# Layer 1 of a two-layer gated cross-attention kernel: four one-bank score slots instead of three, and three one-bank slots for the row maximum instead of two two-bank ones

## The chip, the cores and the metric

One Trainium2 chip, one of its cores. The metric is the device time of one execution in microseconds (us); lower is better. Durations of single instructions come from one profiled execution.

## The reference, cut to what matters

Two decoder layers, each a gated cross-attention and a gated feed-forward, on `x` of shape 16 x 256 x 128 with a context of 16 x 1601 x 128. Sixteen heads of width 8. Only the attention of layer 1 is touched by the change:

```
q = layernorm(x) @ Wq.T;  k = ctx @ Wk.T;  v = ctx @ Wv.T        # 16 heads of 8
scores = einsum('nqhd,nkhd->nhqk', q, k)                         # 256 x 1601 for each of 16 heads
scores = where(mask == 0, -1e10, scores)                         # mask: one 256 x 1601 table for each batch
attn = softmax(scores / sqrt(8), axis=-1)
out = einsum('nhql,nlhd->nqhd', attn, v) @ Wo.T + bo
x = x + tanh(g_xattn[1]) * out
```

Layer 0's attention has the same shapes with a mask over keys only; its feed-forward is a ternary one, and that of layer 1 is a mixture of eight experts.

## The kernel before, in words

**Order of the whole.** Attention of layer 0 (about 50 to 1300 us of the span), its feed-forward (to 1420), attention of layer 1 (1420 to 3127), the experts (to the end). Both attentions come from one function, `attention(layer)`; `first` is true for layer 0.

**One batch of attention.** The 16 batches run in a software pipeline. While batch b has its scores, exponentials and values computed, the same loop computes the row maxima of batch b+1, the keys and queries of batch b+2, the values' inputs of b+1, and the last steps and the output projection of b-1. A batch is a loop of 52 steps `tau`: four groups of four heads (GROUPS) times 13 tiles of 128 keys (KT; the last tile has 65 keys). A step has two units `u` = 2 tau and 2 tau + 1, one for heads of index j = 0 (partitions 0 to 51) and one for j = 1 (partitions 64 to 115); a unit is two heads by 256 queries, which fills one PSUM bank of 512 floats.

**What TensorE does in a step of layer 1** (`pe_body`): it takes two banks with `slot()`; writes the mask into both (`mask_units`, L353 and L355, four 64 x 64 matmuls of 512 columns; L348 for the tile of 65 keys); adds the scores of unit 2 tau (`score_unit`, L364, two matmuls of 256 columns); may compute a slot of row maxima of the next batch (`rowmax_slot`, L400); adds the scores of unit 2 tau + 1; may compute another slot of row maxima; multiplies the exponentials of step tau - 2 by the values (`values`, L376); and then does the side work that hangs on this tau, which takes one more bank by `slot()`: keys at tau 1, 2, 7, 8 (AT_K, L496), normalised x at 3 (L483), the outputs' transpose at 4, 5 (L451), query at 6 (L488), maxima at 9 and 30 (L459), 11 and 13 (L468, L474), values' inputs at 15, 17, 19, 21 (AT_V, L503), the mask's transposes at 23, 25, 27, 29, 32, 34 (AT_T, L515).

**The ring of score banks.** NSB = 3 banks `scores0..2`. `slot()` waits on the semaphore `evac` until the bank used three slots earlier has been read by ScalarE. ScalarE (`act_body`) reads the slots in the same order: the exponential of unit 2 tau, that of 2 tau + 1 (both L545), then the copy of the side work. After taus 14, 27 and 40, and at tau 1, it also copies a finished group of outputs (L550) between the two exponentials. At tau 34 it issues two DMAs (L621, L622) after its copy.

**The row maximum.** The kernel needs the masked maximum over the keys of each query and head before the exponentials. TensorE writes raw scores of the next batch into a slot of the tile `rowmax`, and VectorE reduces it. In layer 1 there are two slots of two banks. A slot holds one head's 128 queries by two key quarters of 401; VectorE adds the mask `mbias` and takes the maximum in one instruction (`tensor_tensor_reduce`, L652, 802 elements), which is followed by an instruction that reads out its accumulator. 64 slots (NRM) a batch; `paired_slots()` spreads them: in 13 steps, six steps have two slots (j = 1 after unit 2 tau, j = 0 after unit 2 tau + 1), four have one and three (3, 7 and 11) have none. Both matmuls of a slot have the same j, thus the same rows of the array. TensorE waits on `rm_free` for a free slot, VectorE on `rm_filled`.

In layer 0 a slot holds one key quarter of both heads of a pair, j = 0 in one bank and j = 1 in the other, and VectorE takes both maxima in one instruction (L646).

**PSUM.** Eight banks: 3 scores, 4 row maximum, 1 outputs (`pv`).

**The other queues.** SyncE loads contexts, masks, keys and queries; GpSimd splits keys and queries into bf16 parts and turns the mask into `mbias` (L739). Each waits in program order.

Of the kernel before, what the change touches and what calls it, by code (L numbers as in the profile page):

```python
# [10 lines left out]
P = 128  # L11
# [49 lines left out]

def paired_slots():

    at, seen = {}, [0, 0]
    units = [26 * m + o for m in range(4) for o in (0, 1, 2, 4, 5, 8, 9, 11, 12, 13, 16, 17, 18, 20, 21, 25)]
    for k, u in enumerate(units):
        j = 1 - u % 2
        i = seen[j]
        seen[j] += 1
        at[u] = (k, j, i // 4, i // 2 % 2, i % 2)  # L70
    return at


HALF_K = NRM // 2
HALF_TAU = TAUS // 2
SPREAD, PAIRED = spread_slots(), paired_slots()
assert all((k < HALF_K) == (p < HP // 2) == (u < UNITS // 2) for u, (k, p, *_) in SPREAD.items())
assert all((k < HALF_K) == (p < HP // 2) == (u < UNITS // 2) for u, (k, j, p, *_) in PAIRED.items())

# [46 lines left out]
def attention(nc, layer, x, stats, ident, ident_bf, d, scratch, kept):  # L126

    first = layer == 0
    with ExitStack() as ctx:
# [9 lines left out]
        bn, mv, ve, rstd, minus_half = stats  # L139
        slots = SPREAD if first else PAIRED  # L140
        kx, qx, vx, probs, outT = kept
# [11 lines left out]
        xnT = sb("xnT", [P, S], F32)  # L153
        mx = sb("mx", [P, QT, 2, HP, 4 if first else 2], F32)
        nm = sb("nm", [P, 2, QT, 2, HP // 2], F32)
# [10 lines left out]
        if first:  # L166
            bk = sb("bk", [P, 1], F32)
            bq = sb("bq", [P, 1], F32)
            bvc = sb("bvc", [P, 1], F32)
            bvb = sb("bvb", [P, P], F32)  # L170
            keep = sb("keep", [P, S2], BF16)
            all_keep = sb("all_keep", [B, S2], U8)
            ones_kept = sb("ones_kept", [B, S2], BF16)
            bias = sb("bias", [B + 1, S2], BF16)
        else:
            mask_in = sb("mask_in", [P, QT, S2], I32)
            mbias = sb("mbias", [P, 2, QT, S2], BF16)
            mbiasT = sb("mbiasT", [P, 2, KT, S], BF16)
            mbiasX = sb("mbiasX", [P, 2, KT - 1, S], BF16)
            masked = sb("masked", [P, 2, 2, RMW], BF16)  # L180
# [19 lines left out]
        pv_free = sem("pv_free")  # L200
        rm_filled = sem("rm_filled")
        rm_free = sem("rm_free")
        half_done = sem("half_done")
# [28 lines left out]
        MAX_IN = 16 * 2  # L232
        RM_FILLED = 2 if first else 1

# [94 lines left out]

        def pe_body(par, exp, mx_on, prep, vals, epi, s0):  # L330
            nxt = 1 - par
            count = [0]

            def slot():
                n = count[0]
                pe.wait_ge(evac, n + 1)
                count[0] = n + 1
                return (s0 + n) % NSB

            def wait_evacuated(n):  # L340
                pe.wait_ge(evac, n + NSB + 1)

# [27 lines left out]
            def values(tau, of, signal=None):  # L370
# [10 lines left out]
                mm.then_inc(pv_done, 1)  # L381

            def rowmax_slot(u):
                k, *what = slots[u]
                if k == 0:
                    pe.wait_ge(parts_in[nxt][0], PARTS_IN)
                    pe.sem_inc(parts_in[nxt][0], -PARTS_IN)  # L387
                if k == HALF_K:
                    pe.wait_ge(parts_in[nxt][1], PARTS_IN)
                    pe.sem_inc(parts_in[nxt][1], -PARTS_IN)  # L390
                pe.wait_ge(rm_free, k + 1)
                if first:
                    p, qt, quarter = what
                    banks = [(0, quarter), (1, quarter)]
                else:
                    j, p, qt, half = what
                    banks = [(j, 2 * half), (j, 2 * half + 1)]
                for c, (j, quarter) in enumerate(banks):
                    rows, o = slice(64 * j, 64 * j + MAX_ROW), quarter * RMO
                    mm = nc.tensor.matmul(rowmax[k % 2][:, 512 * c:512 * c + RMW],  # L400
                                          qx[rows, nxt, p, qt * P:(qt + 1) * P],
                                          kx[rows, nxt, p, o:o + RMW], start=True, stop=True)
                    if first:
                        mm.then_inc(rm_filled, 1)
                if not first:
                    mm.then_inc(rm_filled, 1)

            slot_of = {}
            nmax = 0
            for tau in range(TAUS):  # L410
                if exp:
# [112 lines left out]
            if mx_on:  # L524
                pe.wait_ge(rm_free, NRM)
                pe.sem_inc(rm_free, -NRM)
            if nmax:
                pe.sem_inc(nparts_ready, -nmax)
            return n

        def act_body(par, exp, mx_on, prep, vals, epi, s0):
            nxt = 1 - par
            count = [0]

            def slot():
                n = count[0]
                act.wait_ge(filled, n + 1)
                count[0] = n + 1
                return (s0 + n) % NSB

# [89 lines left out]
        def dve_body(par, exp, mx_on, prep, vals, epi, b):  # L630
            nxt = 1 - par
            for u in range(UNITS):
# [4 lines left out]
                if mx_on and u in slots:  # L637
                    k, *what = slots[u]
                    if k == 0 and not first:
                        dve.wait_ge(mbias_ready, 1)  # L640
                        dve.sem_inc(mbias_ready, -1)
                    dve.wait_ge(rm_filled, RM_FILLED * (k + 1))
                    src = rowmax[k % 2][:, :].rearrange("q (c k) -> q c k", c=2)[:, :, 0:RMW]
                    if first:
                        p, qt, quarter = what
                        nc.vector.tensor_reduce(mx[:, qt, :, p, quarter], src, AX.X, ALU.max)\  # L646
                            .then_inc(rm_free, 1)
                    else:
                        j, p, qt, half = what
                        m = mbias[:, nxt, qt, 2 * half * RMO:2 * half * RMO + 2 * RMO + 1]  # L650
                        over = bass.AP(m.tensor, m.offset, [m.ap[0], (RMO, 2), (1, RMW)])
                        nc.vector.tensor_tensor_reduce(masked[:, k % 2], src, over, 1.0, LOWEST, ALU.add, ALU.max,  # L652
                                                       mx[:, qt, j, p, half:half + 1]).then_inc(rm_free, 1)
                if epi and u == U_NORMALISE:
# [17 lines left out]
            if mx_on:  # L672
                dve.drain()
                nc.vector.tensor_reduce(nm[:, 1], mx[:, :, :, HP // 2:, :], AX.X, ALU.max)\
                    .then_inc(mx_b_ready, 1)
                dve.sem_inc(rm_filled, -RM_FILLED * NRM)
                if not first:
                    dve.sem_inc(mbias_free, 1)
# [165 lines left out]
        def whole_by_slots(eng, body):  # L844
            s0 = 0
            for b, flags in before:
                s0 = (s0 + body(b % 2, s0=s0, **flags)) % NSB
            for b, flags in [(b, steady) for b in range(B - 2)] + after:
                s0 = (s0 + body(b % 2, s0=s0, **flags)) % NSB

# [12 lines left out]
        with nc.Block() as block:  # L863
            @block.tensor
            def _(eng):
                nonlocal pe
                pe = eng
                pe.sem_inc(evac, NSB)
                pe.sem_inc(rm_free, 2)
                whole_by_slots(eng, pe_body)  # L870
# [618 lines left out]
```

## Time and profile before

| | us |
|---|---|
| median of 3 runs | 3516.01 (3514.46 to 3527.02) |
| the profiled execution, its own time | 3522.85 |
| its span in the profile | 3521.1 |
| TensorE busy, whole span | 3158.3 (90%) |
| VectorE busy | 2319.8 (66%) |
| ScalarE busy | 2246.6 (64%) |
| GpSimd busy | 754.9 (21%) |
| mean granted TensorE clock | 0.956 |

The span runs from the first to the last instruction on the core. Busy times of TensorE (PE) are those of its matmuls, whose ends are modelled: matmuls overlap, so busy TensorE may still have gaps in its stream. To see these, compare the starts of successive matmuls. PEld is the loading of weights, which overlaps the matmuls. The granted clock is given as a share of the full 2.4 GHz.

### The profile page before, as it was taken

What the parts mean: (1) busy time and instruction counts of PE and PEld (TensorE: products, weight loads), DVE (VectorE), ACT (ScalarE), POOL (GpSimd) and SP (SyncE); (2) the same over time, 40 slices, a digit from 0 to 9 for tenths busy, and PEclk for the clock granted to TensorE, in tenths of its full rate; (3) what the DMA queues carried; (4) which work ended last, traced back from release to release, by engine and by line L of the source; (5) the groups of instructions that cost most, each with busy time, mean ns of one, the idle gap of its engine ahead of it and who ended that gap; (6) DMA issues with size and microseconds to landing.
All of it is one profiled execution on the core that took longest, in us unless ns stands there. A gap on an engine that the chain in (4) does not pass through costs nothing. (4 is left out here: it accounts for less than half of the span.)

```text
span 3521.1 us, 81516 instructions
## 1 busy us (share of the span) xinstructions
PE 3158.3 (90%) x31648; PEld 1354.1 (38%) x31648; DVE 2319.8 (66%) x4267; ACT 2246.6 (64%) x4420; POOL 754.9 (21%) x675
## 2 busy tenths in 40 slices
PE   0799999999999978299999999999999999869999
PEld 0243333433343325123333333333333333325665
DVE  1888888888888927276666666666666566325555
ACT  0288888888888877126666766666666666742222
POOL 3232222222232012332222222221222211000000
PEclk8699999999999989669999999999999999989999
DMA  4434433443344100443444333333444332010000
GB/s 102 78 68 99 86 68 73 95 92 77 68 84 95 28 8 1 99 83 74 90 90 90 73 83 79 59 76 82 90 90 90 71 79 38 11 37 7 6 6 7
DMA packets 90088, 231.45 MB, mean 66 GB/s; under 512 B 16169, under 2 KB 50393, under 8 KB 83578
## 3 DMA queue, kind: packets, MB, share of 16 engines
q1 hardware_dynamic: 86650, 213.86, 30.6%
q10 hardware_dynamic: 3072, 12.59, 1.5%
q8 instruction: 245, 4.01, 0.5%
q14 instruction: 121, 0.99, 0.1%
HBM read 158.56 MB, written 54.92 MB: 61 GB/s over the span
## 5 line engine op out<-in xcount | busy, mean ns | idle before, releaser
L545 ACT ACTIVATE probs<-a_scores 128x512 f32<-128x512 f32 (+1 forms) x3328 | 1789.4, 598 | 454.3 <-PE a_scores L364 430.6
L652 DVE CUSTOM_DVE_ANT_1 a_masked<-a_rowmax,a_mbias 128x802 bf16<-128x802 f32 x1024 | 980.6, 991 | 587.3 <-PE a_rowmax L400 581.0
L646 DVE TENSOR_REDUCE a_mx<-a_rowmax 128x2 f32<-128x802 f32 x1024 | 971.4, 990 | 203.7 <-PE a_rowmax L400 190.9
L376 PE MATMUL a_pv<-probs,vx 128*9 128x256 f32 (+1 forms) x13344 | 1038.5, 383 | 4.3 <-issue 3.9
L400 PE MATMUL a_rowmax<-kx,qx 49*128 49x401 bf16 x4096 | 897.8, 346 | 116.0 <-PEq L387 75.1
L364 PE MATMUL a_scores<-qx,kx 52*128 52x256 bf16 (+1 forms) x6656 | 948.6, 274 | 13.0 <-issue 4.7
L364 PEld LDWEIGHTS a_scores<-qx,kx 52*128 52x128 bf16 (+1 forms) x6656 | 354.8, 96 | 591.3 <-ACT probs L545 286.8
L400 PEld LDWEIGHTS a_rowmax<-kx,qx 49*128 49x128 bf16 x4096 | 290.4, 95 | 237.2 <-DVE a_mx L646 98.6
L353 PE MATMUL a_scores<-a_mbiasT,ident_bf 64*64 64x512 bf16 x1536 | 314.5, 397 | 73.4 <-ACT probs L545 70.8
L376 PEld LDWEIGHTS a_pv<-probs,vx 128*9 128x9 f32 (+1 forms) x13344 | 198.3, 88 | 389.1 <-issue 269.5
L683 POOL CAST a_nparts<-a_nm 128x16 bf16<-128x16 f32 x64 | 12.7, 198 | 1515.1 <-POOLq L694 990.3
L355 PE MATMUL a_scores<-a_mbiasX,ident_bf 64*64 64x512 bf16 x1536 | 314.5, 402 | 0.0
L1284 ACT ACTIVATE f_sg<-f_pg 128x512 f32<-128x512 f32 x128 | 76.3, 597 | 244.7 <-PE f_pg L1243 244.7
L353 PEld LDWEIGHTS a_scores<-a_mbiasT,ident_bf 64*64 64x64 bf16 x1536 | 92.6, 103 | 349.9 <-ACT probs L545 330.2
L739 POOL TENSOR_SCALAR a_mbias<-a_mask_in 128x1601 bf16<-128x1601 int32 x32 | 180.2, 5632 | 2.4
L496 PE MATMUL a_scores<-a_ctxT,a_wk 128*128 128x400 f32 (+1 forms) x256 | 130.9, 599 | 48.2 <-PEq L494 48.2
L1356 DVE TENSOR_TENSOR f_hT<-f_pu,f_sg 128x512 f32<-128x512 f32 x128 | 88.5, 692 | 94.4 <-PE f_pu L1245 90.2
L1243 PE MATMUL f_pg<-f_xnT,f_w 128*128 128x512 f32 x256 | 135.7, 612 | 13.5 <-PEq L1260 11.3
L609 ACT COPY vx<-a_scores 128x512 f32<-128x512 f32 (+1 forms) x128 | 64.7, 506 | 116.6 <-PE a_scores L503 116.6
L1254 PEld LDWEIGHTS f_po<-f_w,f_hT 128*128 128x128 f32 x1024 | 123.1, 192 | 26.8 <-issue 26.8
L1245 PE MATMUL f_pu<-f_xnT,f_w 128*128 128x512 f32 x256 | 133.2, 602 | 0.0
L503 PE MATMUL a_scores<-a_wv,a_ctxT 128*128 128x128 f32 (+1 forms) x832 | 131.7, 299 | 0.0
(139 smaller groups left out, 2271.0 us busy)
## 6 DMA issues: line engine op xcount, KB each, us to landing
key_parts<-a_kparts SPq DMA_DIRECT2D x64, 600.4 KB, 9.7
kx<-key_parts SPq DMA_DIRECT2D x128, 300.2 KB
a_ctxT<-in_ctxT SPq DMA_DIRECT2D x32, 800.5 KB, 4.4
kx<-key_parts SPq DMA_DIRECT2D x128, 200.1 KB
a_mask_in<-in_mask SPq DMA_DIRECT2D x16, 1601.0 KB, 17.8
kx<-key_parts SPq DMA_DIRECT2D x128, 100.1 KB
qx<-query_parts SPq DMA_DIRECT2D x128, 96.0 KB
a_mbiasX<-a_mbiasT ACTq DMA_DIRECT2D x32, 384.0 KB, 5.1
```

Of the source, the lines that this page charges most:

```text
L353: nc.tensor.matmul(scores[bank_a][rows, :], ident_bf[rows, rows], mbiasT[rows, par, t:t + 1, :].broadcast_to([64, 2, S]), start=True, stop ...
L355: nc.tensor.matmul(scores[bank_b][across, :], ident_bf[rows, rows], mbiasX[rows, par, t:t + 1, :].broadcast_to([64, 2, S]), start=True, st ...
L364: mm = nc.tensor.matmul(scores[bank][0:w, pp * S:(pp + 1) * S], kx[at:at + ROWS, par, p, t * P:t * P + w], qx[at:at + ROWS, par, p, :], st ...
L376: mm = nc.tensor.matmul(pv[at:at + DH + 1, 0:S], vx[0:w, of, t, 2 * (2 * g + pp) + j, :], probs[0:w, (2 * tau + j) % NPB, pp * S:(pp + 1) ...
L400: mm = nc.tensor.matmul(rowmax[k % 2][:, 512 * c:512 * c + RMW], qx[rows, nxt, p, qt * P:(qt + 1) * P], kx[rows, nxt, p, o:o + RMW], start ...
L503: mm = nc.tensor.matmul(scores[bank][0:w, (t - a) * D:(t - a + 1) * D], ctxT[:, nxt, t * P:t * P + w], wv[:, :], start=True, stop=True)
L545: nc.scalar.activation(probs[0:w, u % NPB, :], scores[bank][0:w, :], ACT.Exp, scale=SCALE)\
L646: nc.vector.tensor_reduce(mx[:, qt, :, p, quarter], src, AX.X, ALU.max)\
L652: nc.vector.tensor_tensor_reduce(masked[:, k % 2], src, over, 1.0, LOWEST, ALU.add, ALU.max, mx[:, qt, j, p, half:half + 1]).then_inc(rm_f ...
L739: ins = nc.gpsimd.tensor_scalar(mbias[:, par, qt, :], mask_in[:, qt, :], 0.0, MASKED, ALU.is_equal, ALU.mult)
L1243: nc.tensor.matmul(pg[k % 2][:, :], w1[:, e, c * P:(c + 1) * P], xnT[:, par, :], start=True, stop=True).then_inc(gates_ready, 1)
L1245: nc.tensor.matmul(pu[k % 2][:, :], w3[:, e, c * P:(c + 1) * P], xnT[:, par, :], start=True, stop=True).then_inc(ups_ready, 1)
```

## The change

Only layer 1's attention changes. The ring of score banks has four banks (`nsb`). The row maximum has three slots of one bank, each with one head's 128 queries by one key quarter. A pair `m` of slots is one quarter for both heads, j = 0 and j = 1 one after the other; there are 64 pairs, 128 slots a batch. Pair by pair they are put after both units' scores of a step, one pair in each of 52 steps, and a second pair after the values of steps 2, 6 and 10 of every 13. VectorE takes each slot by itself: 128 instructions of 401 elements in place of 64 of 802. The number of row maximum matmuls stays at 128 a batch. The buffer `mx` has four quarters in place of two halves.

```diff
+NQUARTERS = HP * QT * 4
+MORE_AT = (2, 6, 10)
+def pairs_at(tau):
+    n = tau // 13 * 16 + tau % 13 + sum(t < tau % 13 for t in MORE_AT)
+    return [n], [n + 1] if tau % 13 in MORE_AT else []
...
+        nsb = NSB if first else NSB + 1
...
-        rowmax = [pb(f"rowmax{i}", [P, 1024]) for i in range(2)]
-        scores = [pb(f"scores{i}", [P, 512]) for i in range(NSB)]
+        rowmax = [pb(f"rowmax{i}", [P, 1024 if first else 512]) for i in range(2 if first else 3)]
+        scores = [pb(f"scores{i}", [P, 512]) for i in range(nsb)]
...
+            def rowmax_pairs(pairs):
+                for m in pairs:
+                    p, qt, quarter = m // 8, m // 4 % 2, m % 4
+                    if m in (0, NQUARTERS // 2):
+                        rowmax_half_in(2 * m // NQUARTERS)
+                    for j in range(2):
+                        rows, o = slice(64 * j, 64 * j + MAX_ROW), quarter * RMO
+                        pe.wait_ge(rm_free, 2 * m + j + 1)
+                        nc.tensor.matmul(rowmax[(r0 + 2 * m + j) % 3][:, 0:RMW],
+                                         qx[rows, nxt, p, qt * P:(qt + 1) * P],
+                                         kx[rows, nxt, p, o:o + RMW], start=True, stop=True)\
+                            .then_inc(quarter_filled[j], 1)
...
-                if mx_on and 2 * tau in slots:
+                if mx_on and first and 2 * tau in SPREAD:
                     rowmax_slot(2 * tau)
...
-                if mx_on and 2 * tau + 1 in slots:
+                if mx_on and first and 2 * tau + 1 in SPREAD:
                     rowmax_slot(2 * tau + 1)
+                if mx_on and not first:
+                    rowmax_pairs(pairs_at(tau)[0])
                 if epi and tau < LAG:
-                    pe.wait_ge(evac, 1 + 2 * tau)
+                    pe.wait_ge(evac, nsb - 2 + 2 * tau)
                     values(TAUS - LAG + tau, nxt)
...
+                if mx_on and not first:
+                    rowmax_pairs(pairs_at(tau)[1])
...
+                if mx_on and not first:
+                    for m in pairs_at(u // 2)[u % 2]:
...
+                        for j in range(2):
+                            dve.wait_ge(quarter_filled[j], m + 1)
+                            nc.vector.tensor_tensor_reduce(masked[:, (r0 + 2 * m + j) % 3], rowmax[(r0 + 2 * m + j) % 3][:, 0:RMW],
+                                                           mbias[:, nxt, qt, quarter * RMO:quarter * RMO + RMW],
+                                                           1.0, LOWEST, ALU.add, ALU.max,
+                                                           mx[:, qt, j, p, quarter:quarter + 1]).then_inc(rm_free, 1)
```

## Rows read from the trace of the kernel before

**Rows 1.** The page: busy time and share of the span by engine.

```profile
PE 3158.3 (90%) x31648; PEld 1354.1 (38%) x31648; DVE 2319.8 (66%) x4267; ACT 2246.6 (64%) x4420; POOL 754.9 (21%) x675
```

**Rows 2.** Stretches of layer 1: lead-in, one batch, last batch (PE, PEld, DVE, ACT, POOL).

```profile
1487.00:1557.00 70.00, 59.83 (x198) 17.20 (x195) 60.76 (x130) 10.05 (x18) 23.51 (x14) 0.60 0.67 121
...
1955.00:2052.50 97.50, 92.30 (x1034) 37.15 (x1034) 63.45 (x135) 67.42 (x131) 25.81 (x20) 1.00 0.41 81
3040.00:3120.00 80.00, 68.54 (x831) 21.12 (x828) 1.49 (x5) 58.30 (x112) 2.29 (x6) 1.00 0.01 2
```

**Rows 3.** Timeline of TensorE: the first mask of one batch and of the next.

```profile
1954.92 0.40 PE L353 MATMUL a_scores<-a_mbiasT,ident_bf 64*64 64x512 bf16 x1
...
2052.52 0.40 PE L353 MATMUL a_scores<-a_mbiasT,ident_bf 64*64 64x512 bf16 x1
```

**Rows 4.** Timeline of TensorE: steps 27, 33, 35 and 36 of that batch.

```profile
2010.98 0.40 PE L515 MATMUL a_scores<-ident_bf,a_mbias 128*128 128x128 bf16 x4
...
2012.13 0.37 PE L353 MATMUL a_scores<-a_mbiasT,ident_bf 64*64 64x512 bf16 x1 [0.76 <-ACT probs L545]
...
2021.24 0.37 PE L353 MATMUL a_scores<-a_mbiasT,ident_bf 64*64 64x512 bf16 x1
...
2021.58 0.40 PE L364 MATMUL a_scores<-qx,kx 52*128 52x256 bf16 x4
2021.91 0.62 PE L376 MATMUL a_pv<-probs,vx 128*9 128x256 f32 x8
2022.75 0.37 PE L353 MATMUL a_scores<-a_mbiasT,ident_bf 64*64 64x512 bf16 x1 [0.22 <-ACT probs L545]
...
2025.76 0.62 PE L376 MATMUL a_pv<-probs,vx 128*9 128x256 f32 x8
2027.05 0.37 PE L353 MATMUL a_scores<-a_mbiasT,ident_bf 64*64 64x512 bf16 x1 [0.67 <-ACT probs L545]
...
2028.06 0.62 PE L376 MATMUL a_pv<-probs,vx 128*9 128x256 f32 x8
2028.61 0.40 PE L353 MATMUL a_scores<-a_mbiasT,ident_bf 64*64 64x512 bf16 x1
```

**Rows 5.** Timeline of all engines in the last batch: one step without row maximum.

```profile
3116.96 0.37 PE L353 MATMUL a_scores<-a_mbiasT,ident_bf 64*64 64x512 bf16 x1 [0.22 <-ACT probs L545]
...
3117.73 1.09 ACT L545 ACTIVATE probs<-a_scores 128x512 f32<-128x512 f32 x2 [0.42 <-PE a_scores L364]
...
3118.47 0.37 PE L353 MATMUL a_scores<-a_mbiasT,ident_bf 64*64 64x512 bf16 x1 [0.22 <-ACT probs L545]
```

**Rows 6.** Timeline in layer 0: a row maximum pair side by side, then values.

```profile
708.05 0.34 PE L400 MATMUL a_rowmax<-kx,qx 49*128 49x401 bf16 x2
708.32 0.62 PE L376 MATMUL a_pv<-probs,vx 65*9 65x256 f32 x8
```

**Rows 7.** Timeline in the lead-in of layer 1: VectorE hands a slot back.

```profile
1495.69 0.99 DVE L652 CUSTOM_DVE_ANT_1 a_masked<-a_rowmax,a_mbias 128x802 bf16<-128x802 f32 x1
1495.83 0.51 PE L400 MATMUL a_rowmax<-kx,qx 49*128 49x401 bf16 x2 [1.09 <-DVE a_mx L652]
1496.60 0.08 DVE L652 DVE_READ_ACCUMULATOR2_ANT a_mx<- 128x1 f32 x1
1496.60 0.99 DVE L652 CUSTOM_DVE_ANT_1 a_masked<-a_rowmax,a_mbias 128x802 bf16<-128x802 f32 x1
```

**Rows 8.** Timeline at step 31: a slot is filled, VectorE starts on it.

```profile
2018.26 0.50 PE L400 MATMUL a_rowmax<-kx,qx 49*128 49x401 bf16 x2
...
2018.69 0.62 PE L376 MATMUL a_pv<-probs,vx 128*9 128x256 f32 x8
2018.80 0.99 DVE L652 CUSTOM_DVE_ANT_1 a_masked<-a_rowmax,a_mbias 128x802 bf16<-128x802 f32 x1 [0.30 <-PE a_rowmax L400]
```

**Rows 9.** The page's costliest groups: two VectorE instructions (busy, mean ns | idle before).

```profile
L652 DVE CUSTOM_DVE_ANT_1 a_masked<-a_rowmax,a_mbias 128x802 bf16<-128x802 f32 x1024 | 980.6, 991 | 587.3 <-PE a_rowmax L400 581.0
...
L1356 DVE TENSOR_TENSOR f_hT<-f_pu,f_sg 128x512 f32<-128x512 f32 x128 | 88.5, 692 | 94.4 <-PE f_pu L1245 90.2 <-issue 2.8 <-ACT f_sg L1284 0.8
```

More of the change, by code:

```diff
@@ L59, in spread_slots @@
     return {u: (k, k // 8, k // 4 % 2, k % 4) for k, u in enumerate(units)}
[L62 to L71, printed above, removed]
 HALF_K = NRM // 2
 HALF_TAU = TAUS // 2
-SPREAD, PAIRED = spread_slots(), paired_slots()
+SPREAD = spread_slots()
 assert all((k < HALF_K) == (p < HP // 2) == (u < UNITS // 2) for u, (k, p, *_) in SPREAD.items())
-assert all((k < HALF_K) == (p < HP // 2) == (u < UNITS // 2) for u, (k, j, p, *_) in PAIRED.items())
+NQUARTERS = HP * QT * 4
[3 more added lines that the diff above has]
+    return [n], [n + 1] if tau % 13 in MORE_AT else []
+assert [m for tau in range(TAUS) for part in pairs_at(tau) for m in part] == list(range(NQUARTERS))
 def width(t):
@@ L139, in attention @@
         bn, mv, ve, rstd, minus_half = stats
-        slots = SPREAD if first else PAIRED
+        nsb = NSB if first else NSB + 1
         kx, qx, vx, probs, outT = kept
@@ L153, in attention @@
         xnT = sb("xnT", [P, S], F32)
-        mx = sb("mx", [P, QT, 2, HP, 4 if first else 2], F32)
+        mx = sb("mx", [P, QT, 2, HP, 4], F32)
         nm = sb("nm", [P, 2, QT, 2, HP // 2], F32)
@@ L232, in attention @@
         MAX_IN = 16 * 2
-        RM_FILLED = 2 if first else 1
         with nc.Block() as block:
@@ L328, in _, with pe_body @@
                 stats_pool(pool)
-        def pe_body(par, exp, mx_on, prep, vals, epi, s0):
+        def pe_body(par, exp, mx_on, prep, vals, epi, s0, b):
             nxt = 1 - par
+            r0 = (b + 1) * 2 * NQUARTERS % 3
             count = [0]
@@ L381, in values, with rowmax_half_in @@
                 mm.then_inc(pv_done, 1)
+            def rowmax_half_in(half):
+                pe.wait_ge(parts_in[nxt][half], PARTS_IN)
+                pe.sem_inc(parts_in[nxt][half], -PARTS_IN)
             def rowmax_slot(u):
[L384 to L390, printed above, removed]
@@ L391, in rowmax_slot @@
-                pe.wait_ge(rm_free, k + 1)
[L392 to L398, printed above, removed]
-                    rows, o = slice(64 * j, 64 * j + MAX_ROW), quarter * RMO
[L400 to L404, printed above, removed]
@@ L405, in rowmax_slot @@
-                if not first:
-                    mm.then_inc(rm_filled, 1)
+                k, p, qt, quarter = SPREAD[u]
+                if k in (0, HALF_K):
+                    rowmax_half_in(k // HALF_K)
+                pe.wait_ge(rm_free, k + 1)
+                for j in range(2):
+                    rows, o = slice(64 * j, 64 * j + MAX_ROW), quarter * RMO
+                    nc.tensor.matmul(rowmax[k % 2][:, 512 * j:512 * j + RMW],
+                                     qx[rows, nxt, p, qt * P:(qt + 1) * P],
+                                     kx[rows, nxt, p, o:o + RMW], start=True, stop=True).then_inc(rm_filled, 1)
@@ new lines, in rowmax_pairs @@
+            def rowmax_pairs(pairs):
[7 more added lines that the diff above has]
+                        nc.tensor.matmul(rowmax[(r0 + 2 * m + j) % 3][:, 0:RMW],
+                                         qx[rows, nxt, p, qt * P:(qt + 1) * P],
+                                         kx[rows, nxt, p, o:o + RMW], start=True, stop=True)\
+                            .then_inc(quarter_filled[j], 1)
@@ L524, in pe_body @@
             if mx_on:
-                pe.wait_ge(rm_free, NRM)
-                pe.sem_inc(rm_free, -NRM)
+                n_rm = NRM if first else 2 * NQUARTERS
+                pe.wait_ge(rm_free, n_rm)
+                pe.sem_inc(rm_free, -n_rm)
             if nmax:
@@ L538, in slot @@
                 count[0] = n + 1
[L539 removed]
+                return (s0 + n) % nsb
             def exp_unit(u):
@@ L631, in dve_body @@
             nxt = 1 - par
+            r0 = (b + 1) * 2 * NQUARTERS % 3
             for u in range(UNITS):
@@ L636, in dve_body @@
                         .then_inc(mx_a_ready, 1)
[L637 to L642, printed above, removed]
-                    src = rowmax[k % 2][:, :].rearrange("q (c k) -> q c k", c=2)[:, :, 0:RMW]
[L644 to L653, printed above, removed]
+                if mx_on and first and u in SPREAD:
+                    k, p, qt, quarter = SPREAD[u]
+                    dve.wait_ge(rm_filled, 2 * (k + 1))
+                    src = rowmax[k % 2][:, :].rearrange("q (c k) -> q c k", c=2)[:, :, 0:RMW]
+                    nc.vector.tensor_reduce(mx[:, qt, :, p, quarter], src, AX.X, ALU.max).then_inc(rm_free, 1)
@@ new lines, in dve_body @@
+                if mx_on and not first:
+                    for m in pairs_at(u // 2)[u % 2]:
+                        p, qt, quarter = m // 8, m // 4 % 2, m % 4
+                        if m == 0:
+                            dve.wait_ge(mbias_ready, 1)
+                            dve.sem_inc(mbias_ready, -1)
+                        for j in range(2):
+                            dve.wait_ge(quarter_filled[j], m + 1)
[3 more added lines that the diff above has]
+                                                           mx[:, qt, j, p, quarter:quarter + 1]).then_inc(rm_free, 1)
@@ L675, in dve_body @@
                     .then_inc(mx_b_ready, 1)
-                dve.sem_inc(rm_filled, -RM_FILLED * NRM)
+                if first:
+                    dve.sem_inc(rm_filled, -2 * NRM)
+                else:
+                    for j in range(2):
+                        dve.sem_inc(quarter_filled[j], -NQUARTERS)
                 if not first:
@@ L867, in _ @@
                 pe = eng
-                pe.sem_inc(evac, NSB)
-                pe.sem_inc(rm_free, 2)
+                pe.sem_inc(evac, nsb)
+                pe.sem_inc(rm_free, len(rowmax))
                 whole_by_slots(eng, pe_body)
```

13 lines of the change are left out of this document (7 added, 6 removed).

## The prediction

> **What bounds the kernel now.** I read the page first: TensorE is busy for 90% of the span, VectorE 66%, ScalarE 64% [rows 1]. Then busy time by stretch: in a batch of layer 1 TensorE is busy for 92.3 of 97.5 us, ScalarE 67.4, VectorE 63.5; in the last batch, which has no row maximum and little side work, TensorE has 68.5 of 80.0 and ScalarE 58.3 [rows 2]. So TensorE is nearly the bound, but its gaps are larger than its busy share shows, since the modelled ends of matmuls overlap (a mask matmul is shown with 0.40 us, and the scores behind it start after 0.34). I therefore went to the timeline and compared starts.
>
> A batch takes 97.6 us from first mask to first mask [rows 3]. A step's own work on TensorE: mask to scores 0.34, scores to values 0.33, values to the next mask 0.55 (2028.06 to 2028.61), 1.22 in all. Step 33, with no row maximum and no side work, has just this, but took 1.51 [rows 4]. The wait is on ScalarE's exponential, that is, on the ring of banks. In the last batch the loop is bare: mask at 3116.96, exponentials from 3117.73 (0.77 later), the first of the two done some 0.60 later, next mask 0.14 after that: 1.51 a step, because with three banks the second bank of a step is the first of the step before [rows 5]. A step with two slots of row maximum needs 1.56 by its own work (2027.05 to 2028.61) and hides the loop.
>
> I walked the 52 steps of that batch and compared each with its own work:
> - eight steps without slots and side work (33 is one), 0.28 each: 2.2
> - five with short side work (3, 9, 11, 29, 30), held to about 2.0 because one more bank is taken: 1.6
> - steps 1 and 27, where ScalarE copies a finished group between the exponentials: 0.4 and 0.8 (27 shows 0.76 idle) [rows 4]: 1.2
> - steps 34 and 35, behind ScalarE's two DMA issues: 0.2 and 0.74 (35: values at 2025.76, own work 0.55, next mask at 2027.05) [rows 4]: 0.95
> - some 0.03 in each of thirty others: 0.9
>
> Together 6.9 us of waiting on the ring in each batch.
>
> **The change part by part.** *The fourth bank.* A step's second bank is now the second bank of two steps earlier. The loop is 0.77 + 1.09 + 0.14 = 2.0 over two steps [rows 5], 1.0 a step, under TensorE's 1.22. With side work the ring is used three slots a step: one step's wait is then the old 1.51 loop, and such a step has at least 1.22 + 0.17 + 0.2 of work. So the 6.9 go away, but for 0.3 that I leave at step 35: ScalarE is away for some 1.2 us longer there than the spare bank covers in full. ScalarE keeps up: two exponentials go through in 1.0 us (1.09 less the overlap with the next), against a step of 1.39. What is late next is VectorE's hand-back of slots, below.
>
> *The pairs.* Number and size of the row maximum matmuls stay. Before, two slots in a step cost 0.34 (1.56 less 1.22 [rows 4]): four matmuls, two to each half of the rows, so 0.17 for two side by side. A lone slot also cost 0.34, since both its matmuls are of one head: its two start at 2018.26 and values follow 0.43 later [rows 8], against 0.27 for two side by side [rows 6]. Before: 24 steps with two and 16 with one, 40 x 0.34 = 13.6. After: 52 pairs behind the scores at 0.17, and 12 pairs behind the values, where nothing covers the switch, at 0.27 [rows 6]: 12.1. Saved 1.5 a batch.
>
> *VectorE's instructions.* 802 elements take 991 ns and 512 take 692 [rows 9], 1.03 ns an element, so 401 take 0.58. The read-out starts 0.08 before the main one ends, and the next instruction starts with it (0.91 start to start for 0.99) [rows 7]: 0.50 a slot, 1.0 a pair, 64 us a batch against 58.5 now. This is no bound by itself. Its ends are: below, half of the 0.91 (0.46); above, no overlap at all, 0.58 + 0.08 = 0.66, and at the far end the 0.91 of the whole one. I take 0.50, as the overlap is seen in every such row.
>
> The Trainium skill, VectorE: DVE Perf Modes, section "The TRN2 errata", speaks against this change: it says that each instruction pays a fixed cost (its formula (N + 151) / 0.96 gives 575 ns at 401, an estimate) and advises tiles of 512 elements or more. Whether the fixed part is hidden under the instruction before decides between 0.50 and 0.66, the forecast and the second rival.
>
> *The new wait on slots.* A slot's matmul runs 0.34 [rows 6]; VectorE starts 0.04 after the last end (2018.26 + 0.50, then 2018.80) [rows 8], so 0.38 after the pair's start; it is done after 0.58; TensorE restarts 0.06 after a read-out ends (the one that starts at 1495.69 with the instruction shown and lasts 0.08; then 1495.83) [rows 7]. With three slots, the second matmul of a pair needs the first slot of the pair before: 0.38 + 0.58 + 0.06 = 1.02 after that pair's start. Steps of one pair are 1.22 + 0.17 = 1.39 apart: no wait. The second pair of a step comes 0.27 + 0.55 = 0.82 later: it waits 0.20. TensorE's queue is in order, so side work and the next mask wait behind it. The next pair, 0.84 after that (0.27 + 0.34 + 0.23), finds VectorE one pair behind: its slot is free at 0.38 + 2 x 0.50 + 0.64 = 2.02, it is due at 1.86: 0.16 more, unless side work lies between. Of 12 extra pairs 6 have side work (steps 2, 6, 15, 19, 23, 32): 6 x 0.20 + 6 x 0.36 = 3.4 us a batch lost. Bounds: 0 if VectorE is at 0.46 and hands back a little sooner; about 8 at 0.66 (below).
>
> *At no cost.* The larger `mx` reductions (0.1 us) run on VectorE, a third idle. GpSimd and DMA work is unchanged; maxima are read by TensorE at steps 9 and 30 and finished six or more us before. The shorter batch takes 5% off the time that key loads have; in the batch read they are issued right after step 9 and wanted at 26, over 20 us later. If that cover failed, TensorE would stand at step 26.
>
> **The sum.** A steady batch: -6.9 - 1.5 + 3.4 + 0.3 = -4.7; 14 of them, -65.8. Batch 14, without keys and queries: -4.3. The last batch has no row maximum, so it gets the whole of the ring: 48 x 1.22 + 4 x 1.43 (the 65-key step has 0.21 more in its masks) + 2.3 of side work = 66.6 for 80.0: -13.4. The lead-in of layer 1 is paced by VectorE: 60.8 busy of 70.0 [rows 2], 64 slots at 0.91 become 128 at 0.50: +5. Total -78.5. From the profiled execution's 3522.85 (span 3521.1, 1.75 around it) this is 3444.4; the median of the runs shown lies 6.8 lower, so 3437.5.
>
> **Rivals.**
> 1. *The forecast's mechanism, slot waits hardly there.* If hand-back is quicker than 1.02 or side work absorbs it, the 3.4 of 15 batches come back: 3437 - 51 = 3386. For it: an idle VectorE (a third). Against: the row's own 0.91. Chance 0.13.
> 2. *Slot waits eat the gain.* At 0.66 to 0.68 a slot, an extra pair waits 0.29 and the next one 0.51, so 8 a batch: -6.9 - 1.5 + 8 + 0.3 = 0; with -13 for the last batch and +12 for the lead-in (128 x 0.68 = 87 for 59, of which TensorE's own work there hides about half): 3515. For it: 401 elements have never been run here. Against: every row of this instruction shows the overlap. Chance 0.12.
> 3. *VectorE becomes the bound, slower.* From 0.74 a slot, 128 slots and 3 us of VectorE's other work take more than 97.6, and VectorE paces every batch. At 0.80: 102 + 3, so +8 in 15 batches, +43 in the lead-in, -13 in the last: 3666. At the 0.91 of a whole instruction: 117 + 3, +22 in 15 batches, +58, -13: 3891. I price it at 3666. It takes a cost that doesn't fall with size, which 692 at 512 speaks against. Chance 0.05.
> 4. *The ring does not hold the step.* If another cycle keeps the 1.5 (values before exponentials, GpSimd), 3.4 is paid for 1.5: 3516 + 29 + 5 = 3550. Against: the wait before the mask names the exponential, and the 1.51 adds up from it. Chance 0.04.
>
> **From cases to numbers.** Forecast 0.62, its own range 3410 to 3465 (slot waits between 1.5 and 5 a batch; the clock, granted at 1.00 in the batch read, can fall for some us in any execution, and the runs shown differ by 12.6). The four rivals as given; 0.04 unassigned. The range for 8 in 10 holds the forecast, rival 1, and part of the way to rival 2: 3384 to 3488. Half a per cent, 17.6 us, is about what a measurement of this kernel can tell from no change. Faster: 0.62 + 0.13 + a third of rival 2 and most of the rest, 0.82; same 0.10; slower 0.08.
>
> **What would show it.** A steady batch of about 93 us; steps without side work of 1.22 in the last batch and near 1.39 elsewhere, no idle "<- ACT probs" before the mask in either; VectorE's instruction near 0.58, 0.50 start to start; a wait of the row maximum's weights on VectorE 12 to 18 times a batch, all around steps 2, 6 and 10 of 13; a last batch of about 67. It is wrong if these waits stand in one-pair steps too, if the step stays at 1.5 in the last batch, or if the clock falls more often as TensorE's stream gets denser.

## The result and the profile after

The changed kernel takes 3423.14 us (median of 4 runs, 3420.74 to 3436.2), the kernel before 3516.63 (4 runs): ratio 0.9739, 95% interval 0.9722 to 0.9757, 93.5 us faster. A second set of runs gave 0.9729 (0.9704 to 0.9755). The forecast was 3437 in a range of 3384 to 3488.

The page of the profile after (span 3420.6): nearly the same TensorE busy time in a shorter span, and VectorE's instruction at its new size.

```profile
PE 3155.4 (92%) x31648; PEld 1316.6 (38%) x31648; DVE 2413.0 (71%) x6315; ACT 2244.1 (66%) x4420; POOL 754.7 (22%) x675
...
L661 DVE CUSTOM_DVE_ANT_0 a_masked<-a_rowmax,a_mbias 128x401 bf16<-128x401 f32 x2048 | 1073.5, 575 | 408.6 <-PE a_rowmax L408 403.0
```

Of the groups of instructions by line one, the mask's matmul: first in the kernel before (the page), then after.

```profile
L353 PE MATMUL a_scores<-a_mbiasT,ident_bf 64*64 64x512 bf16 x1536 | 314.5, 397 | 73.4 <-ACT probs L545 70.8
```

```profile
L355 PE MATMUL a_scores<-a_mbiasT,ident_bf 64*64 64x512 bf16 x1536 | 313.3, 401 | 2.2 <-issue 1.6 <-ACT probs L555 0.2 <-PEq L425 0.2
```

TensorE's busy time hardly moved (3158.3 in [rows 1]); what went is the time between. Ahead of this mask matmul TensorE was idle for 73.4 us in all, 70.8 of it on the exponential; after it is 2.2 us. These sums are smaller than the time won, since the modelled ends of matmuls hide part of each gap; the steps, start to start, show it in full (below). The weight load of this mask is still shown idle until the exponential ends (148.0 us from 1610 to 2920), but the steps lose nothing by it.

Busy time by stretch: the lead-in, a batch, the last batch (columns as in [rows 2]).

```profile
1486.80:1562.40 75.60, 70.96 (x194) 21.86 (x194) 64.84 (x256) 10.11 (x18) 23.51 (x14) 0.52 0.62 113
...
2035.00:2127.00 92.00, 92.00 (x1038) 34.65 (x1034) 69.04 (x262) 67.25 (x131) 25.84 (x20) 1.00 0.44 87
2955.00:3020.00 65.00, 64.87 (x824) 19.71 (x820) 1.03 (x5) 57.75 (x111) 2.29 (x6) 1.00 0.01 3
```

Against [rows 2], TensorE in a steady batch is busy for all of it, and in the last batch too. The lead-in is longer: the first mask comes at 1562.46 where it was 1556.83, with the first row maximum at the same place (1486.83 and 1486.89).

Timeline of TensorE after, the first mask of one batch and of the next: 92.18 us, where [rows 3] has 97.60.

```profile
2033.90 0.40 PE L355 MATMUL a_scores<-a_mbiasT,ident_bf 64*64 64x512 bf16 x1
...
2126.08 0.40 PE L355 MATMUL a_scores<-a_mbiasT,ident_bf 64*64 64x512 bf16 x1
```

Timeline of TensorE and VectorE after, steps 44, 45 and the start of 46 of that batch: a step of one pair, then one with a second pair.

```profile
2113.50 0.40 PE L355 MATMUL a_scores<-a_mbiasT,ident_bf 64*64 64x512 bf16 x1
...
2114.08 0.34 PE L408 MATMUL a_rowmax<-kx,qx 49*128 49x401 bf16 x2
...
2114.34 0.62 PE L378 MATMUL a_pv<-probs,vx 128*9 128x256 f32 x8
2114.45 0.58 DVE L661 CUSTOM_DVE_ANT_0 a_masked<-a_rowmax,a_mbias 128x401 bf16<-128x401 f32 x1 [0.31 <-PE a_rowmax L408]
2114.89 0.40 PE L355 MATMUL a_scores<-a_mbiasT,ident_bf 64*64 64x512 bf16 x1
...
2114.95 0.57 DVE L661 CUSTOM_DVE_ANT_0 a_masked<-a_rowmax,a_mbias 128x401 bf16<-128x401 f32 x1
...
2115.46 0.34 PE L408 MATMUL a_rowmax<-kx,qx 49*128 49x401 bf16 x2
...
2116.28 0.53 PE L408 MATMUL a_rowmax<-kx,qx 49*128 49x401 bf16 x2
...
2116.74 0.40 PE L355 MATMUL a_scores<-a_mbiasT,ident_bf 64*64 64x512 bf16 x1
...
2117.32 0.49 PE L408 MATMUL a_rowmax<-kx,qx 49*128 49x401 bf16 x2
```

The step of one pair takes 1.39, as worked out from the rows before: no wait is left in it. VectorE starts 0.37 after the pair and 0.50 after its own last start. The second pair starts 0.82 after the first, and its two matmuls, side by side, are shown with 0.53 in place of 0.34: the second one started 0.19 late. The next pair, at 2117.32, is 0.15 longer than 0.34 too. The list of waits (1610 to 2920 us, about 14 batches) names only this last kind as a wait on VectorE, 13.8 us in all; the other shows in durations alone:

```profile
PEld a_rowmax L408 <- DVE a_mx L661: 13.8, 87, 0.2
```

Timeline of the last batch after: the bare step is 1.22, where [rows 5] has 1.51.

```profile
3012.23 0.40 PE L355 MATMUL a_scores<-a_mbiasT,ident_bf 64*64 64x512 bf16 x1
...
3013.45 0.40 PE L355 MATMUL a_scores<-a_mbiasT,ident_bf 64*64 64x512 bf16 x1
```

**Where the 93.5 us are.** 14 steady batches at 92.17 for 97.60: 76.0. Batch 14, 88.0 for 93.1: 5.1. The last, 65.1 for 80.0: 14.9. The lead-in: -5.6. Together 90.4. The other 3 are within what executions of one kernel differ by (below).

### The profile page after: what moved, and what is told of

It is laid out like the page before. It is cut to its first block and busy times, and to the rows that moved or that the text cites. A ratio compares the mean times of both kernels' runs of the same rounds, so it can differ in the third digit from the quotient of the medians.

```text
span 3420.6 us, 83580 instructions
## 1 busy us (share of the span) xinstructions
PE 3155.4 (92%) x31648; PEld 1316.6 (38%) x31648; DVE 2413.0 (71%) x6315; ACT 2244.1 (66%) x4420; POOL 754.7 (22%) x675
## 5 line engine op out<-in xcount | busy, mean ns | idle before, releaser
L661 DVE CUSTOM_DVE_ANT_0 a_masked<-a_rowmax,a_mbias 128x401 bf16<-128x401 f32 x2048 | 1073.5, 575 | 408.6 <-PE a_rowmax L408 403.0
L366 PE MATMUL a_scores<-qx,kx 52*128 52x256 bf16 (+1 forms) x6656 | 779.6, 275 | 9.9 <-ACT probs L555 4.4
L396 PE MATMUL a_rowmax<-kx,qx 49*128 49x401 bf16 x2048 | 460.3, 348 | 71.1 <-PEq L387 41.4
L366 PEld LDWEIGHTS a_scores<-qx,kx 52*128 52x128 bf16 (+1 forms) x6656 | 265.4, 96 | 548.9 <-ACT probs L555 286.1
L408 PE MATMUL a_rowmax<-kx,qx 49*128 49x401 bf16 x2048 | 428.5, 346 | 39.9 <-PEq L387 35.6
L408 PEld LDWEIGHTS a_rowmax<-kx,qx 49*128 49x128 bf16 x2048 | 131.1, 94 | 200.1 <-issue 116.2
L396 PEld LDWEIGHTS a_rowmax<-kx,qx 49*128 49x128 bf16 x2048 | 147.7, 94 | 154.8 <-DVE a_mx L652 98.8
L355 PEld LDWEIGHTS a_scores<-a_mbiasT,ident_bf 64*64 64x64 bf16 x1536 | 85.2, 103 | 242.8 <-ACT probs L555 163.1
L661 DVE DVE_READ_ACCUMULATOR2_ANT a_mx<- 128x1 f32 x2048 | 169.5, 83 | 0.0
L1371 DVE TENSOR_TENSOR f_hT<-f_pu,f_sg 128x512 f32<-128x512 f32 x128 | 88.5, 692 | 93.6 <-PE f_pu L1260 89.3
```

The lines of the kernel that those rows point to most:

```text
L355: nc.tensor.matmul(scores[bank_a][rows, :], ident_bf[rows, rows], mbiasT[rows, par, t:t + 1, :].broadcast_to([64, 2, S]), start=True, stop ...
L366: mm = nc.tensor.matmul(scores[bank][0:w, pp * S:(pp + 1) * S], kx[at:at + ROWS, par, p, t * P:t * P + w], qx[at:at + ROWS, par, p, :], st ...
L396: nc.tensor.matmul(rowmax[k % 2][:, 512 * j:512 * j + RMW], qx[rows, nxt, p, qt * P:(qt + 1) * P], kx[rows, nxt, p, o:o + RMW], start=True ...
L408: nc.tensor.matmul(rowmax[(r0 + 2 * m + j) % 3][:, 0:RMW], qx[rows, nxt, p, qt * P:(qt + 1) * P], kx[rows, nxt, p, o:o + RMW], start=True, ...
L661: nc.vector.tensor_tensor_reduce(masked[:, (r0 + 2 * m + j) % 3], rowmax[(r0 + 2 * m + j) % 3][:, 0:RMW], mbias[:, nxt, qt, quarter * RMO: ...
```

## The experiments

All ratios are to the kernel before, run on the same chip in turn. "A batch" is a steady one, read as the sum of the medians of its 52 steps over eleven batches.

| kernel | ring | slots of a bank | ratio (95%) | a batch, us | last batch, us |
|---|---|---|---|---|---|
| before | 3 | 2 of two banks | 1 | 97.60 | 80.0 |
| the change | 4 | 3 | 0.9739 (0.9722 to 0.9757) | 92.17 | 65.1 |
| e1_ring3 | 3 | 3 | 1.0095 (1.0062 to 1.0127) | 98.54 | 80.0 |
| e2_ring3_slots4 | 3 | 4 | 0.9968 (0.9955 to 0.9982) | 96.11 | 80.0 |
| e3_one_head | 4 | 3 | 1.0054 (1.0035 to 1.0074) | 99.78 | 65.1 |
| e4_behind_side | 4 | 3 | 0.9696 (0.9678 to 0.9714) | 91.39 | 65.1 |
| e7_first_pair_early | 4 | 3 | 0.9639 (0.9620 to 0.9659) | 90.03 | 65.1 |
| e5_ahead_of_scores | 4 | 3 | 0.9625 (0.9607 to 0.9642) | 89.52 | 65.1 |
| e6_slots2 | 4 | 2 | 1.0054 (1.0035 to 1.0073) | 99.61 | 65.1 |

### The ring back to three banks

```diff
-        nsb = NSB if first else NSB + 1
+        nsb = NSB if first else 3
```

> The changed kernel with the ring of scores put back to three banks; pairs and three one-bank slots stay. Theory A (the ring gave the gain): a bare step is held at the loop of 1.51 us instead of 1.39, steps with short side work at 2.0, the steps after a group copy with side work and after the two DMA issues wait 0.5 to 1.0; together 6.5 to 7 us a batch over the 92.2 now, so 98.9, and the last batch back to 80.0 from 65.1: 3423 + 15 x 6.7 + 15 = 3539, range 3520 to 3555, that is, slower than the kernel before by some 20. Rival (the pairs gave the gain, the ring little): within 20 us of 3423.

Measured: 3546.5, ratio 1.0095, slower than before. A batch is 98.54 and the last one is back at 80.0. The forecast of 3539 held within its range. So with three slots and no fourth bank the pairs make the kernel slower; the fourth bank gives 6.4 us a batch and 14.9 in the last.

### Four slots, with the ring at three

```diff
-            r0 = (b + 1) * 2 * NQUARTERS % 3
+            r0 = (b + 1) * 2 * NQUARTERS % 4
...
-        rowmax = [pb(f"rowmax{i}", [P, 1024 if first else 512]) for i in range(2 if first else 3)]
+        rowmax = [pb(f"rowmax{i}", [P, 1024 if first else 512]) for i in range(2 if first else 4)]
```

with `% 4` at the other places where the slot is picked too, and the ring as in e1_ring3.

> As e1_ring3, with four one-bank slots for the row maximum in place of three (eight banks in all). Theory A says that with three slots an extra pair waits 0.20 for VectorE's hand-back, and the pair after it 0.16; with four slots neither waits, and the ring's loop hides part of the second: 2.5 us a batch less than e1_ring3, 38 us in all: about 3500. Rival (the extra pair's cost is the switch between tile shapes, not a wait on VectorE): within 8 us of e1_ring3.

Measured: 3503.1, 96.11 a batch, 2.43 less than e1_ring3 (expected 2.5). Step 41 of a batch, with its second pair, in both. With three slots (e1_ring3):

```profile
2353.37 0.37 PE L355 MATMUL a_scores<-a_mbiasT,ident_bf 64*64 64x512 bf16 x1
...
2354.76 0.53 PE L408 MATMUL a_rowmax<-kx,qx 49*128 49x401 bf16 x2
2355.22 0.40 PE L355 MATMUL a_scores<-a_mbiasT,ident_bf 64*64 64x512 bf16 x1
```

With four (e2_ring3_slots4):

```profile
2318.10 0.37 PE L355 MATMUL a_scores<-a_mbiasT,ident_bf 64*64 64x512 bf16 x1
...
2319.49 0.34 PE L408 MATMUL a_rowmax<-kx,qx 49*128 49x401 bf16 x2
2319.76 0.40 PE L355 MATMUL a_scores<-a_mbiasT,ident_bf 64*64 64x512 bf16 x1
```

The 0.53 becomes 0.34 and the mask follows 0.27 after the pair's start in place of 0.46. The wait is one for a slot, and the 0.27 is what a pair behind the values costs without it. This kernel against the one before, both with three score banks, also compares the pairs with the old slots, without a wait for a slot: 96.11 for 97.60, the 1.5 of the forecast. That the number fits so well is in part luck: the ring holds steps in both kernels (a step of one pair takes 1.51 here, where its own work is 1.39), and hides some of what the pairs save.

### Both slots of a pair from one head

```diff
-                    p, qt, quarter = m // 8, m // 4 % 2, m % 4
+                    p, qt, half, head = m // 8, m // 4 % 2, m // 2 % 2, m % 2
...
-                        rows, o = slice(64 * j, 64 * j + MAX_ROW), quarter * RMO
+                        quarter = 2 * half + j
+                        rows, o = slice(64 * head, 64 * head + MAX_ROW), quarter * RMO
```

and the same on VectorE.

> The changed kernel with both slots of a pair from one head (two key quarters, the heads in turn), so that the two matmuls use the same rows of the array and can't run side by side. Number and size of all instructions stay. Theory A: 0.17 us more for each of 64 pairs, 10.9 a batch, less 2 because the slots then come later and the extra pair's waits shrink: 8.9 x 15 = +133, 3556, range 3540 to 3590. Rival (side by side is worth little, as the mask and values bound the step): under +40.

Measured: 3532.9, ratio 1.0054; against the change's 0.9739 that is 3.15% of 3516, +111, below the 133 and the range. A step of one pair is 1.56 for 1.39, the 0.17 as expected. A step with a second pair is 2.00 for 1.85, only 0.15 more, and the step behind it 1.56 for 1.54: the matmuls in a row give VectorE the time that TensorE waited for before. I had taken 2 us a batch for that; it was 3.3 (64 x 0.17 = 10.9, measured 7.6). What side by side is worth in this kernel stands: without it the whole gain is gone.

### The second pairs behind the side work

```diff
-MORE_AT = (2, 6, 10)
+MORE_AT = (2, 8, 15, 17, 19, 23, 27, 29, 32, 34, 41, 47)
...
-    n = tau // 13 * 16 + tau % 13 + sum(t < tau % 13 for t in MORE_AT)
-    return [n], [n + 1] if tau % 13 in MORE_AT else []
+    n = tau + sum(t < tau for t in MORE_AT)
+    return [n], [n + 1] if tau in MORE_AT else []
...
-                if mx_on and not first:
-                    rowmax_pairs(pairs_at(tau)[1])
...
+                if mx_on and not first:
+                    rowmax_pairs(pairs_at(tau)[1])
             n = count[0]
             pe.wait_ge(evac, n)
```

> The changed kernel with the twelve second pairs of a batch moved: ten behind the side work of steps 2, 8, 15, 17, 19, 23, 27, 29, 32, 34, and two at steps 41 and 47 without side work. Theory A: behind side work of 0.37 us or more the slot is already free, so the waits of 0.2 and 0.15 go in ten of twelve: 2.5 us a batch, 37 in all: 3386, range 3375 to 3400. Rival (no wait on VectorE there, or it turns up elsewhere): within 8 us of 3423.

Measured: 3410.9, ratio 0.9696, a batch 91.39: 0.8 saved where 2.5 were expected. A miss of the expectation, and its cause can be read off the steps. At step 15 the second pair now adds 0.27 and no wait (2.75 for 2.48 of the step without it), but step 16 is 1.57 for 1.39 (medians over the steady batches, as in the table). The second pair now stands right before the next step: the next pair starts 0.84 after it, under 1.02, and waits 0.18. The wait had moved, from one side of the second pair to the other. Ten such waits of 0.18 and two of 0.35 at 41 and 47 are 2.5 a batch, against 12 x 0.19 + 6 x 0.15 = 3.2 in the change.

### The first pair ahead of the scores in steps with two

```diff
+                if mx_on and not first and tau % 13 in MORE_AT:
+                    rowmax_pairs(pairs_at(tau)[0])
+                if exp:
                     score_unit(2 * tau, bank_a)
...
-                if mx_on and not first:
+                if mx_on and not first and tau % 13 not in MORE_AT:
                     rowmax_pairs(pairs_at(tau)[0])
```

> The changed kernel with only this edit: at steps 2, 6 and 10 of 13 the first pair is put between the masks and the scores in place of behind the scores. Theory of the 1.02 us: the wait of 0.19 before each of 12 second pairs goes, that of 0.18 after those without side work stays: extra steps 1.66 in place of 1.85, batch 92.17 to 90.0, 33 us in all: about 3390, range 3380 to 3402. Rival (no wait on VectorE): within 8 us of 3423.

Measured: ratio 0.9639, 35 under the change by ratio, a batch 90.03. Step 41 and the start of 42:

```profile
2101.86 0.40 PE L355 MATMUL a_scores<-a_mbiasT,ident_bf 64*64 64x512 bf16 x1
...
2102.20 0.34 PE L408 MATMUL a_rowmax<-kx,qx 49*128 49x401 bf16 x2
...
2102.70 0.62 PE L378 MATMUL a_pv<-probs,vx 128*9 128x256 f32 x8
2103.25 0.34 PE L408 MATMUL a_rowmax<-kx,qx 49*128 49x401 bf16 x2
2103.52 0.40 PE L355 MATMUL a_scores<-a_mbiasT,ident_bf 64*64 64x512 bf16 x1
...
2104.09 0.52 PE L408 MATMUL a_rowmax<-kx,qx 49*128 49x401 bf16 x2
```

The pairs of the step are 1.05 apart and both run in 0.34; the step is 1.66. The next, 0.84 later, still waits 0.18. Same instructions, same banks, another order: 35 us.

### And the second pairs at steps with side work

The edit before, with `MORE_AT = (2, 8, 15, 17, 19, 23, 27, 29, 30, 32, 34, 41)`, counted over all 52 steps as in e4_behind_side.

> The changed kernel with the second pairs at steps 2, 8, 15, 17, 19, 23, 27, 29, 30, 32, 34 (all with side work) and 41, and in these steps the first pair between the masks and the scores, the second behind the values. Theory (a pair waits when it starts less than 1.02 us after the pair before it): the gaps are now 0.27 + 0.55 + 0.34 = 1.16 to the first, 0.17 + 0.33 + 0.55 = 1.05 to the second, and 0.84 plus the side work to the next, so only the one after step 41 waits. The batch goes from 92.17 by 3.2 less 0.3 to about 89.3, 43 us in all: about 3380, range 3368 to 3392. Rival (an extra pair costs what it does through the switch of tile shapes, or scores that come 0.17 later hold up ScalarE): no better than the 3411 of the one behind side work.

Measured: ratio 0.9625, a batch 89.52 (expected 89.3). Less than 0.2% under the one before, the intervals overlap, but the batch is 0.5 shorter in the profile. Steps 15 to 20 alternate 2.75 and 1.39: no wait. Left are 0.18 after step 41, as expected, and a wait that was not: steps 29 and 30 both have two pairs, the first pair of step 30 comes 0.95 after the second of step 29 (2086.01 and 2085.06), under 1.02, and its second matmul starts 0.07 late. The rest of step 30's 1.94 is the transposes' side work, which costs more behind a pair than behind the values. This is the best version of the study: 3390.8 us where the kernel before took 3523.1 on that chip.

### Two slots

```diff
-            r0 = (b + 1) * 2 * NQUARTERS % 3
+            r0 = (b + 1) * 2 * NQUARTERS % 2
```

with `% 2` at the other places where the slot is picked too, and two tiles `rowmax` of one bank.

> The changed kernel with two one-bank slots for the row maximum in place of three; seven banks in use. If VectorE takes 0.50 a slot and hands back 1.02 us after the fill, then the second matmul of a pair must wait 1.52 after the pair before it: 0.13 in a step of one pair (1.39 becomes 1.52), and 0.7 for a second pair. Batch about 9 us longer, 101; 140 us in all, 3565, range 3535 to 3600; the last batch stays at 65.1. Rival (VectorE's time per slot hidden by slack elsewhere): under +50.

Measured: 3539.2, ratio 1.0054, +111 by ratio against the change, at the lower end of the expected range and under its 140; a batch 99.61. The mechanism holds and the count was off. The expectation had also left out the lead-in of layer 1, which grew by 14 us (89.6 for 75.6 from first row maximum to first mask). Timeline of TensorE, steps 39 to 41:

```profile
2258.20 0.45 PE L408 MATMUL a_rowmax<-kx,qx 49*128 49x401 bf16 x2
...
2259.71 0.34 PE L408 MATMUL a_rowmax<-kx,qx 49*128 49x401 bf16 x2
...
2261.10 0.45 PE L408 MATMUL a_rowmax<-kx,qx 49*128 49x401 bf16 x2
...
2262.61 0.34 PE L408 MATMUL a_rowmax<-kx,qx 49*128 49x401 bf16 x1 [0.15 <-DVE a_mx L661]
```

A pair that waits 0.12 delays the next pair by as much, which then is 1.51 behind and finds its slot free; so every other pair waits, not every one. A wait in a queue that runs in order pays for the next one.

### Both kernels once more

> The changed kernel once more, for a second profile of it and a second ratio to the kernel before. If what separates the measured gain of 93 from the forecast's 79 is in the steady steps, a batch is again 92.2 and the ratio again 0.974 (3416 to 3432 where the kernel before is at 3516). Rival (a few us of it are chance: stalls in which TensorE waits for nothing shown, and the clock that falls behind them): the batches' sum over 14 x 92.17 differs from the 13.7 of the first profile by 5 us or more.

> The kernel before once more, for a second profile. Steady batches again 97.6 where nothing stalls. The batches 0 to 13 were 23.7 us over 14 x 97.6 in the first profile, 13.7 over 14 x 92.17 in that of the change: if the excess belongs to the kernel, it is again 20 or more; if it is chance, it lies anywhere between 8 and 25.

Measured: the change again 92.17 a batch, ratio 0.9729; the kernel before again 97.60. What batches 0 to 13 took over 14 steady ones was 23.7 and 15.8 us in the two profiles of before, 13.6 and 20.7 in those of the change. So the excess differs by some 8 us between two executions of one kernel, and the two kernels don't differ in it by more than that. Much of it looks like this, in the first profile of before and in that of the change: TensorE stands though it waits for nothing that the profile shows.

```profile
2782.51 0.39 PE L364 MATMUL a_scores<-qx,kx 52*128 52x256 bf16 x2
2786.34 0.37 PE L364 MATMUL a_scores<-qx,kx 52*128 52x256 bf16 x1 [3.44 <-issue]
...
2788.10 0.63 PE L353 MATMUL a_scores<-a_mbiasT,ident_bf 64*64 64x512 bf16 x1
```

```profile
1884.94 0.53 PE L408 MATMUL a_rowmax<-kx,qx 49*128 49x401 bf16 x2
1887.02 1.16 PE L512 MATMUL a_scores<-a_wv,a_ctxT 128*128 128x128 f32 x8 [1.55 <-issue]
```

In the first case the mask's matmul is at 0.63 behind the stall, 0.40 else. TensorE had stood for 3.44 us, and behind it the granted clock is 0.50, that is 1.2 in place of 2.4 GHz, which adds to the cost of the stall:

```profile
2782.00:2786.00 4.00, 0.90 (x9) 0.28 (x8) 0.33 (x2) 1.18 (x2) 0.00 (x0) 0.83 0.93 199
2786.00:2790.00 4.00, 3.66 (x28) 1.15 (x31) 1.43 (x3) 1.20 (x3) 0.00 (x0) 0.50 1.05 390
```

What the stall is was not tried, and its cause is open. Two things stand beside it in the trace. The DMA engines are fully busy (shares of 0.93 and 1.05 above, with a write of keys of 600 KB under way), but they are so for some 20 us on end in every batch, mostly without a stall. And one packet of the DMA queue of kind "instruction" moves during this stall; such packets come about a dozen times a batch, mostly without a stall too.

## Why the prediction was right

By its own steps:

- **The ring, 6.9 a batch: right in kind, 7.1 by the steps after.** e1_ring3 shows 6.4, as in it the ring's loop covers some of the waits for slots and a step of one pair (own work 1.39) is nearer to the loop than one without (1.22); its steps are at the 1.51 and 2.0 that were read. The step of 1.22 came in the last batch exactly.
- **0.3 left at step 35: not there.** The step is 1.39.
- **The pairs, -1.5: right.** 0.17 behind the scores, 0.27 behind the values, both without a wait for a slot (steps of 1.39 in the change, and 1.66 in e7_first_pair_early). That e2_ring3_slots4 saves just 1.5 as well is in part luck, as said there. For the 0.10 between the two places the Trainium skill, TensorEngine Tiling (Array Packing), section "Key Properties", has a cause: a change of tile shape drains TensorE. The trace agrees as far as it goes: the pair costs more only where it stands between matmuls of other shapes. No run here tests it apart from the place.
- **VectorE's slot, 0.58 long and 0.50 apart: right.** 575 ns, 0.50. The Trainium skill's formula, there for a `tensor_tensor` add, in VectorE: DVE Perf Modes, section "The TRN2 errata", gave 575 as well. The Trainium skill's advice in the same section against tiles under 512 elements weighs little here: most of the fixed part overlaps the instruction before, and what two instructions of 401 cost over one of 802 is 0.08 us (2 x 0.50 for 0.92). That is 93 us more busy time in all (1073.5 for 980.6), on an engine with room.
- **The waits for slots, 3.4: right in place and size.** 0.19 for 0.20, 0.15 for 0.16; 3.2 by the steps, 2.4 where the ring's loop covers some.
- **A batch, -4.7: measured -5.4.** This is the term that was small, by three parts: the residue of 0.3 is not there, the waits are 0.2 less, and the ring had held back 0.2 more than 6.9. That last part is in the side work, whose own cost I had read from steps held by the ring. The steps after show it: 0.37, 0.12, 0.28, 0.33 and 0.12 in steps 3, 9, 11, 29 and 30 (step 9 takes 1.51, less 1.39). With this these five steps needed 1.50 to 1.68 each before and took 2.00: 2.0 us held by the ring, where the prediction has 1.6. For the whole batch, 92.17 less 3.2 of waits and 12.1 of pairs, plus 13.6 of the old slots, is 90.5 of own work in the kernel before, 7.1 under its 97.6. What a step hides can't be read from the step that hides it.
- **The last batch, -13.4: measured -14.9, by a slip of counting.** The 80.0 of before runs from the first mask of the batch to the mask of its last step, 51 steps; the sum of 66.6 has 52. Without the last step of 65 keys (1.43) the same sum gives 65.2, and 65.1 was measured, so the 1.22 and the 2.3 of side work in it were right. First before, then after:

```profile
3039.97 0.40 PE L353 MATMUL a_scores<-a_mbiasT,ident_bf 64*64 64x512 bf16 x1
...
3119.98 0.38 PE L348 MATMUL a_scores<-a_mbiasT,ident_bf 65*65 65x512 bf16 x1 [0.22 <-ACT probs L545]
```

```profile
2954.39 0.40 PE L355 MATMUL a_scores<-a_mbiasT,ident_bf 64*64 64x512 bf16 x1
...
3019.54 0.41 PE L350 MATMUL a_scores<-a_mbiasT,ident_bf 65*65 65x512 bf16 x1
```

- **The lead-in, +5: +5.6, near in size, the reason only in part.** VectorE's busy time in it did grow by 4.1 ([rows 2] and the stretch above). But e2_ring3_slots4 gives VectorE the same instructions with four slots, and its lead-in is 68.4, less than the 69.9 of before:

```profile
1486.13:1554.51 68.38, 66.52 (x194) 20.41 (x195) 63.74 (x254) 10.13 (x18) 23.50 (x14) 0.55 0.69 123
```

  With two slots it is 89.6. So the number of slots decides here more than VectorE's pace, and that the pace alone gave the right size is in part luck. The granted clock in the lead-in also differs (0.60 before, 0.52 after); what of the 5.6 is due to it was not tried.
- **The sum.** Fourteen batches of 0.73 are 10.2, with 0.8 for batch 14 and 1.5 for the last, less 0.6: 11.9 of the 15 us between forecast and result. The other 3 are less than what the stalls of two executions differ by.

The rivals: the second (0.66 a slot) and third fell with the 0.50; the fourth with the step of 1.22. The first did not come by itself, since the waits are there; but e7 and e5 get most of it (35 and 40 us by ratio, of the 51 priced) by order alone. The expected sign, that waits show around steps 2, 6 and 10 of 13 only, came true; the count on the chain of waits (6 a batch) was lower than the 12 to 18 named, because the profile books the other twelve as longer matmuls. The last sign of being wrong, a clock that falls more often, did not come: the mean granted clock is 0.954 after and was 0.956.

## What to carry to other kernels

When a ring of buffers holds a step, add up the loop (fill, latency, read, hand-back) and compare it with the step's own work, both from starts and not from busy shares; a spare buffer is worth the difference in every step where the loop is longer, and nothing in the others. When a buffer is made smaller to pay for it, work out the least distance between two fills (here 1.02 us for three slots) and lay the fills out by it on both sides: moving one by its distance to the one before only, as in e4_behind_side, shifts the wait to the other side. And of two matmuls that use half the rows each, pair those that can run side by side: in this kernel that alone is 111 us.

## What the runs showed of the hardware that was not expected

- Two matmuls side by side, the second released late, are shown as one group of longer duration (0.53 for 0.34) and not as idle time; the wait has no row of its own.
- With a slot wait in every second pair and not in every pair, 0.12 of lateness cost 0.06 a step (e6_slots2).
- TensorE stalls behind nothing that the profile shows came in each of the four profiles of the two kernels, several at the same steps of the same batches: so their places are partly fixed, and only their size is left to chance. Step 18 of batch 12 of before was 4.4 and 4.1 us longer than its median, step 19 of batch 3 of the change 1.6 and 2.7 us. Where the clock fell behind a stall, the next step was longer too (2.1 us in both profiles of before, step 19 of batch 12).
